# An adaLN-conditioned attention and MLP block: the order of the opening

## Chip, cores and metric

One core of one Trainium2 chip. The metric is the device time of one execution in microseconds (us), lower is better. The runs of the kernel before have a median of 171.88 us.

## What is computed

x has 8 batches of 256 tokens and 128 channels, all in float32. Cut to what matters:

```python
def _adaln(x, c, ...):
    sc = silu(c)
    shift = sc @ shift_w.T + shift_b
    scale = clip(sc @ scale_w.T + scale_b + 1.0, 0.1, 10.0)
    norm = maximum(linalg.norm(x, axis=-1, keepdims=True) * C ** -0.5, EPS)
    return x / norm * norm_w * scale[:, None, :] + shift[:, None, :]

def _attention(x, attention_mask, ...):          # 16 heads of 8 channels
    q, k, v = ...                                # x @ qkv_w.T, by heads
    attn = einsum('bhnd,bhmd->bhnm', q, k) * 8 ** -0.5
    attn = where(mask == 0, -inf, attn); attn = where(all_inf, 0.0, attn)
    return (softmax(attn) @ v) @ proj_w.T + proj_b

x = x + _attention(_adaln(x, c, ...), mask, ...)
x = x + _mlp(_adaln(x, c, ...), ...)             # silu(x1) * x2 @ w2.T + b2
```

## The kernel before

The program is written by hand, engine by engine: each engine has its list of instructions, and semaphores join them. An instruction waits for the semaphores named ahead of it, and everything behind it on the same engine waits with it. SP issues most of the DMAs, POOL some.

Channels lie on the 128 partitions, the 2048 tokens along the free axis. The tokens are taken in five pieces (PIECES, line 49): piece 0 is batch 0, piece 1 batch 1, pieces 2 to 4 two batches each. In the opening every piece e goes through these steps:

- ACT squares x (square, line 851), PE multiplies by a matrix of 1/128 (mean_square, line 561), ACT takes logarithm and exponential (inverse_norm, line 867), DVE multiplies x with the result (norm, line 1116), ACT scales by the gain and adds the shift of the batch (shifted, line 873). That is h.
- The gain and the shift come from the condition: exponential on ACT (line 921), three operations on DVE (lines 1081 to 1087), two matmuls (scale_and_shift, line 544), four operations on DVE (gains, line 1098).
- PE makes q and k of the piece (query and key, lines 573 and 585) and, for pairs of batches, the values (values, line 596). q and k are split into three bfloat16 parts: ACT makes the first (lines 883 and 893), DVE the rest (lines 1125 and 1133), DVE or POOL the second and third parts.
- The parts go by DMA into rows of q_stack and k_stack: six row transfers for q and six for k for each piece (Q_PARTS and K_PARTS, lines 37 and 38, say which part goes into which slot). SP issues the q rows of pieces 0 and 1 (first_stacks, line 354), POOL their k rows (first_k_stack, line 475). Further rows hold the additive mask of each batch (mask_rows, line 342) and ones (ones_rows, line 337).

Both stacks are filled with constants first: DVE fills k_stack 0 and 1 and q_stack 0 (lines 1074 to 1079), ACT q_stack 1 (line 918). Which batches have any valid key is found by the flags: DVE (flags, line 1089), PE (flags_by_channel, line 550) and a copy on DVE (line 1235), whose result ACT needs for the first part of k.

Then comes one long loop over p (line 809) of 64 units, 8 for each batch, a unit being two heads. In step p PE makes the scores of unit p (query_scores, line 619) and, eight steps later (LEAD), those of the transposed kind that ACT exponentiates (key_scores, line 685, and line 1016). DVE takes the maxima of unit p from the first kind (maxima, line 1158). The banks of the first kind form a ring of three, which DVE drains. Between the scores stand the steps of pieces 2 to 4 at fixed p, by tables (PRE_Q to PRE_REST_K, lines 56 to 61): query(2) at p = 1, key(2) at 2, values(1) at 3 and so on; on DVE norm(3) at 0, norm(4) and the rest of q of piece 2 at 2, the rest of k of piece 2 at 3. ACT has its opening in one list (lines 918 to 954) ahead of the first exponential. Behind the loop comes the MLP.

keep_clock(n) (line 555) is n matmuls whose result nobody reads. PE's opening is:

```python
            keep_clock(WARM[0])
            mean_square(0)
            scale_and_shift()
            flags_by_channel()
            mean_square(1)
            keep_clock(WARM[1])
            query(0)
            key(0)
            query(1)
            key(1)
            mean_square(2)
            values(0)
            mean_square(3)
            mean_square(4)
```

## Time and profile before

| | |
|---|---|
| timed runs | 170.59 and 173.17 us, median 171.88 us |
| profiled execution | 169.94 us, its span 168.0 us |
| PE busy | 146.6 us, 87% of the span |
| DVE busy | 141.4 us, 84% |
| ACT busy | 133.7 us, 80% |
| POOL busy | 83.6 us, 50% |
| granted TensorE clock | 1.0 (2.4 GHz) |

Times in the rows are from the span's start. PE is TensorE's matmuls, PEld its weight loads, DVE VectorE, ACT ScalarE, POOL GpSimd, SPq the queue on which SP issues its DMAs. L351 is line 351 of the kernel before. A row of the order of time gives start, duration, engine, line, operation, out<-in, partitions x elements of both, how many instructions are merged, and, in brackets, idle time of the engine ahead of it and what ended it. A float32 matmul shows as two instructions.

### The profile page before, as it was taken

How to read it: one execution, taken by the hardware profiler on the slowest of the kernel's cores; microseconds unless marked ns; L12 is line 12 of the kernel's file. 1: busy time of each engine (PE TensorE's matmuls, PEld its weight loads, DVE VectorE, ACT ScalarE, POOL GpSimd, SP SyncE). 2: the span in 40 equal slices, each digit the busy share in tenths (PEclk: the TensorE clock that was granted, in tenths of full speed). 3: DMA queues.
4: the chain of work that ended last, by engine and by line, in shares of the span. 5: the costliest groups of instructions: out<-in, count | busy, mean ns of one | idle time of the engine just before them, and what ended most of it. 6: DMA issues, size and time to landing. Idle time of an engine off the chain costs nothing.

```text
span 168.0 us, 3688 instructions
## 1 busy us (share of the span) xinstructions
PE 146.6 (87%) x1312; PEld 74.4 (44%) x1312; DVE 141.4 (84%) x236; ACT 133.7 (80%) x249; POOL 83.6 (50%) x135
## 2 busy tenths in 40 slices
PE   7878787969799999899889899897989999998992
PEld 7654233524234333233333343331316866785870
DVE  8866899899899999887999797994455999959992
ACT  8489866988698998978999878999778764897740
POOL 8429957494475624651365650356000665426660
PEclk9999999999999999999999999999999999999999
DMA  3867551646203455321031130120210300010103
GB/s 94 228 231 220 151 156 40 190 134 201 56 4 102 122 167 147 111 77 52 2 101 32 47 86 6 63 66 4 74 53 0 122 7 2 0 62 0 62 4 125
DMA packets 15336, 14.28 MB, mean 85 GB/s; under 512 B 2718, under 2 KB 14422, under 8 KB 15318
## 3 DMA queue, kind: packets, MB, share of 16 engines
q1 hardware_dynamic: 13910, 13.12, 26.0%
q0 software_dynamic: 1408, 0.93, 2.1%
q8 instruction: 11, 0.18, 0.5%
q14 instruction: 7, 0.06, 0.1%
HBM read 4.34 MB, written 3.15 MB: 45 GB/s over the span
## 4 chain that ended last, share of the span: by engine, by line
PE 39%; DVE 18%; ACT 15%; issue 12%; DMA 7%; POOL 6%; SPq 1%; DVEq 0%; ACTq 0%; POOLq 0%
ACT p_exp L1016 11%; PE bank L722 11%; DVE neg_max L1165 8%; PE bank L635 7%; POOL gated_lo L538 6%; PE bank L701 5%; DMA q_stack<-max_rows 2%; DMA o_num<-o_rows 2%; PE bank L666 2%; PE bank L675 2%; PE bank L772 2%; PE bank L582 1%; DMA q_stack<-parts 1%; DVE k_stack L1075 1%; PE bank L774 1%
## 5 line engine op out<-in xcount | busy, mean ns | idle before, releaser
L1165 DVE TENSOR_REDUCE neg_max<-bank 128x2 f32<-128x512 f32 x128 | 81.7, 687 | 7.2 <-PE bank L635 6.5
L1016 ACT ACTIVATE p_exp<-bank 128x512 f32<-128x512 f32 x128 | 69.3, 594 | 10.3 <-PE bank L701 9.2
L722 PE MATMUL bank<-p_exp,v_all 128*25 128x256 f32 x512 | 40.3, 388 | 0.5
L635 PE MATMUL bank<-k_stack,q_stack 62*128 62x256 bf16 x256 | 25.2, 272 | 7.4 <-DVE neg_max L1165 4.9
L538 POOL TENSOR_TENSOR gated_lo<-rs,gated_hi 128x512 fp32r<-128x512 f32 x14 | 18.4, 1316 | 26.4 <-ACT gated_hi L1045 25.2
L701 PE MATMUL bank<-q_stack,k_stack 64*128 64x256 bf16 x256 | 25.1, 270 | 5.6 <-ACT p_exp L1016 4.7
L515 POOL DMA_DIRECT2D q_stack<-max_rows x32 | 17.8, 557 | 19.4 <-ACT max_rows L965 14.9
L635 PEld LDWEIGHTS bank<-k_stack,q_stack 62*128 62x128 bf16 x256 | 8.3, 94 | 32.5 <-DVE neg_max L1165 27.9
L701 PEld LDWEIGHTS bank<-q_stack,k_stack 64*128 64x128 bf16 x256 | 11.1, 94 | 13.9 <-ACT p_exp L1016 8.4
L722 PEld LDWEIGHTS bank<-p_exp,v_all 128*25 128x25 f32 x512 | 9.4, 102 | 15.7 <-ACT p_exp L1016 7.9
L499 POOL CAST max_parts<-neg_max 128x16 bf16<-128x16 f32 x16 | 3.2, 198 | 23.6 <-DVE neg_max L1165 23.6
L1045 ACT ACTIVATE gated_hi<-rs 128x512 fp32r<-128x512 f32 x14 | 8.8, 629 | 6.1 <-DVE rs L1298 6.1
L772 PE MATMUL bank<-h_hi,w_parts 128*128 128x512 f32 x32 | 13.1, 408 | 0.5 <-DVE rs L1298 0.3
L1290 DVE SCALAR_TENSOR_TENSOR xn<-bank,small_sb,h 128x512 f32<-128x512 f32 x16 | 11.9, 743 | 1.1 <-ACT h L1052 1.1
L774 PE MATMUL bank<-h_hi,w_parts 128*128 128x512 f32 x32 | 12.5, 391 | 0.0
L1298 DVE SCALAR_TENSOR_TENSOR rs<-bank,small_sb,xn 128x512 f32<-128x512 f32 x16 | 12.0, 751 | 0.6
L773 PE MATMUL bank<-h_lo,w_parts 128*128 128x512 f32 x32 | 12.5, 390 | 0.0
L1052 ACT ACTIVATE h<-bank,small_sb 128x512 f32<-128x512 f32 x16 | 10.9, 680 | 1.5 <-PE bank L774 1.5
L479 POOL DMA_DIRECT2D k_stack<-parts x12 | 6.6, 558 | 5.4 <-ACT parts L899 5.4
L439 POOL TENSOR_TENSOR parts<-rest,parts 128x512 bf16<-128x512 f32 (+1 forms) x8 | 8.1, 1040 | 0.0
L772 PEld LDWEIGHTS bank<-h_hi,w_parts 128*128 128x128 f32 x32 | 6.0, 188 | 4.0 <-issue 1.8
L774 PEld LDWEIGHTS bank<-h_hi,w_parts 128*128 128x128 f32 x32 | 6.0, 188 | 1.3
(116 smaller groups left out, 216.9 us busy)
## 6 DMA issues: line engine op xcount, KB each, us to landing
q_stack<-parts SPq DMA_DIRECT2D x18, 128.0 KB
k_stack<-parts SPq DMA_DIRECT2D x18, 128.0 KB
o_rows<-o_sb SPq DMA_DIRECT2D x8, 256.0 KB, 2.1
o_den<-o_rows SPq DMA_DIRECT2D x8, 128.0 KB, 3.1
o_num<-o_rows SPq DMA_DIRECT2D x8, 128.0 KB, 3.3
out_t<-o_num SPq DMA_DIRECT2D x8, 128.0 KB, 1.9
back<-back_w SPq DMA_DIRECT2D x1, 832.0 KB, 8.5
x_sb<-x_t SPq DMA_DIRECT2D x3, 256.0 KB, 5.8
```

The lines of the kernel that those rows point to most:

```text
L515: pool.dma_start(q_stack[first:first + 2, c % STACKS, q0:q0 + 4, at * N:(at + 1) * N], max_rows[G * r:G * (r + 1), k % 2, :]).then_inc(s_m ...
L538: nc.gpsimd.tensor_tensor(gated_lo[:, n % GB, :], gated[:, n % GB, :], gated_hi[:, n % GB, :].bitcast(F32), ALU.subtract).then_inc(s_gated ...
L635: mm = nc.tensor.matmul(scores[r][:, t * N:(t + 1) * N], q_stack[rows, c % STACKS, g, at + t * 128:at + (t + 1) * 128], k_stack[rows, c % ...
L701: mm = nc.tensor.matmul(bank[:, RING + (v + r) % RING, t * N:(t + 1) * N], k_stack[rows, c % STACKS, g, at + t * 128:at + (t + 1) * 128], ...
L722: mm = nc.tensor.matmul(bank[32 * j:32 * j + V_WINDOW, 6 + b % 2, half * N:(half + 1) * N], v_all[:, b, t, :, :].rearrange("p h w -> p (h ...
L772: nc.tensor.matmul(out, w_hi, h2_hi[:, c, :], start=True, stop=False)
L773: nc.tensor.matmul(out, w_hi, h2_lo[:, c, :], start=False, stop=False)
L774: nc.tensor.matmul(out, w_lo, h2_hi[:, c, :], start=False, stop=True).then_inc(s_w1, 1)
L1016: nc.scalar.activation(p_exp[:, u % 4, par, :, :], bank[:, RING + v % RING, :].rearrange("p (t q) -> p t q", t=KT), ACT.Exp, scale=D ** -0 ...
L1165: nc.vector.tensor_reduce(out=neg_max[:, k % 2, :, par, g], in_=bank[:, n % RING, :].rearrange("p (t k) -> p t k", t=KT), axis=AX.X, op=AL ...
L1290: nc.vector.scalar_tensor_tensor(out=silu[:, n % 2, :], in0=bank[:, first, :], scalar=vec[:, V_B1 + m:V_B1 + m + 1], in1=sig_x1[:, n % 2, ...
L1298: nc.vector.scalar_tensor_tensor(out=gated[:, n % GB, :], in0=bank[:, first + 1, :], scalar=b1, in1=silu[:, n % 2, :], op0=ALU.add, op1=AL ...
```

## The change

PE takes the scale and shift matmuls as before, but the flags only behind mean_square(1), and mean_square(3), values(0) and mean_square(4) behind the scores of units 0, 1 and 2. ACT starts with the exponential of the condition, squares piece 1 only behind inverse_norm(0), fills q_stack 1 in two halves, and takes inverse_norm(1) behind shifted(0) and square(3) and values(0) later. ACT issues the last q row and the last k row of batch 0, SP one more k row of it (slot 5), POOL the other four. DVE fills k_stack 1 behind the condition and takes norm(0) ahead of the gains; the additive mask comes right behind them; norm(3) and norm(4) move from p = 0 and 2 to p = 1 and 3. On SP the weights are loaded ahead of piece 1, the mask behind it. POOL makes its last constants when the condition is ready. keep_clock stands in four places (8, 2, 3, 4) in place of two (8, 6).

```diff
--- before.py
+++ after.py
@@ -22,7 +22,7 @@
 NC = TOK // CH
 BC = CH // N
 KT = N // 128
-WARM = (8, 6)
+WARM = (8, 2, 3, 4)
 VW = D + 1
 V_AT = 16
 V_WINDOW = V_AT + VW
@@ -37,12 +37,14 @@
 Q_PARTS = [0, 0, 0, 1, 1, 2]
 K_PARTS = [0, 1, 2, 0, 1, 0]
 SLOTS = len(Q_PARTS)
+LAST_Q, LAST_K, SHARED_K = Q_PARTS.index(2), K_PARTS.index(2), SLOTS - 1
 PITCH = 8
 HEAD_ROWS = D * PITCH
 ROW_MASK = 55
 ROW_MAX = 62
 STACK_DMAS = 2 * SLOTS + BC
-FIRST_DMAS = SLOTS + 1
+FIRST_DMAS = (SLOTS + 3, SLOTS + 1)
+FIRST_K_DMAS = (SLOTS - 2, SLOTS)
 STACKS = 3
 HALVES = 2 * B
 UNITS = B * G
@@ -55,8 +57,9 @@
 TINY = float(2 ** -63)
 PRE_Q = (-1, -1, 1, 4, 8)
 PRE_K = (-1, -1, 2, 6, 8)
-PRE_V = (-1, 3, 5, 7)
-PRE_NORM = (-1, -1, -1, 0, 2)
+PRE_V = (1, 3, 5, 7)
+PRE_MEAN = (-1, -1, -1, 0, 2)
+PRE_NORM = (-1, -1, -1, 1, 3)
 PRE_REST_Q = (-1, -1, 2, 5, 8)
 PRE_REST_K = (-1, -1, 3, 7, 9)
 
@@ -327,15 +330,15 @@
 
             load_x(0)
             sp.dma_start(small_sb[:, :], small).then_inc(s_in, 16)
-            sp.dma_start(mask_sb[:, :], mask).then_inc(s_in_mask, 16)
             sp.dma_start(front[:, :], front_w).then_inc(s_wa, 16)
             load_x(1)
+            sp.dma_start(mask_sb[:, :], mask).then_inc(s_in_mask, 16)
             for e in range(2, NP):
                 load_x(e)
             sp.dma_start(back[:, :], back_w).then_inc(s_wb, 16)
 
             def ones_rows(i):
-                sp.wait_ge(s_fill_q[i], 1)
+                sp.wait_ge(s_fill_q[i], 2 if i == 1 else 1)
                 sp.dma_start(q_stack[ROW_MASK:C:HEAD_ROWS, i, :, :],
                              ones_row[:, :].unsqueeze(1).to_broadcast([1, 2 * G, CH])).then_inc(s_ones[i], 16)
 
@@ -352,9 +355,12 @@
                                      parts[:, PART_BUFFERS[e], side, j, at]).then_inc(s_stack[e], 16)
 
             def first_stacks(b):
-                for j in range(3):
+                for j in range(3 if b else 2):
                     sp.wait_ge((s_part0, s_split, s_last)[j][0], b + 1)
                     part_rows(b, j, q_stack, 0, Q_PARTS)
+                    if b == 0 and j == 0:
+                        sp.wait_ge(s_part0[1], 1)
+                        sp.dma_start(k_stack[SHARED_K:C:PITCH, 0, :, 0:N], parts[:, 0, 1, 0, 0:N]).then_inc(s_stack[0], 16)
 
             def stacks_of(e, j):
                 if j == 0:
@@ -385,7 +391,7 @@
                                  s_or[c] if c < NC - 1 else s_last_den[at], 16)
                 sp.dma_start(o_num[:, c, at * N:(at + 1) * N], rows[:, 0:D, :]).then_inc(s_or[c], 16)
 
-            sp.wait_ge(s_const, 7)
+            sp.wait_ge(s_const, 6)
             ones_rows(0)
             sp.wait_ge(s_fill_k[0], 1)
             sp.wait_ge(s_mask, 5)
@@ -414,15 +420,17 @@
         @block.gpsimd
         def _(pool):
             nc.gpsimd.memset(mean_w[:, :], 1.0 / C).then_inc(s_const, 1)
+            nc.gpsimd.memset(eye8[:, :], 0.0).then_inc(s_const, 1)
             nc.gpsimd.memset(ident[:, :], 0.0).then_inc(s_const, 1)
-            nc.gpsimd.memset(eye8[:, :], 0.0).then_inc(s_const, 1)
-            pool.wait_ge(s_const, 3)
+            pool.wait_ge(s_const, 2)
             nc.gpsimd.affine_select(out=eye8[:, :], in_=eye8[:, :], compare_op=ALU.not_equal, fill=1.0, base=0,
                                     pattern=[[-1, B]], channel_multiplier=1).then_inc(s_const, 1)
+            nc.gpsimd.memset(ones[:, :], 1.0).then_inc(s_const, 1)
+            pool.wait_ge(s_const, 3)
+            pool.wait_ge(s_cond, 3)
+            nc.gpsimd.memset(ones_row[:, :], 1.0).then_inc(s_const, 1)
             nc.gpsimd.affine_select(out=ident[:, :], in_=ident[:, :], compare_op=ALU.not_equal, fill=1.0, base=0,
                                     pattern=[[-1, C]], channel_multiplier=1).then_inc(s_const, 1)
-            nc.gpsimd.memset(ones[:, :], 1.0).then_inc(s_const, 1)
-            nc.gpsimd.memset(ones_row[:, :], 1.0).then_inc(s_const, 1)
             nc.gpsimd.memset(zero_row[:, :], 0.0).then_inc(s_const, 1)
             heads = v_all.rearrange("p b t h w -> p (b t h) w")
             nc.gpsimd.memset(heads[:, :, D:VW], 1.0).then_inc(s_const, 1)
@@ -475,11 +483,11 @@
             def first_k_stack(b, j):
                 pool.wait_ge((s_part0, s_split, s_last)[j][1], b + 1)
                 for slot in range(SLOTS):
-                    if K_PARTS[slot] == j:
+                    if K_PARTS[slot] == j and not (b == 0 and slot == SHARED_K):
                         pool.dma_start(k_stack[slot:C:PITCH, 0, :, b * N:(b + 1) * N],
                                        parts[:, 0, 1, j, b * N:(b + 1) * N]).then_inc(s_first_k[b], 16)
 
-            for j in range(3):
+            for j in range(2):
                 first_k_stack(0, j)
             first_k_stack(1, 0)
             for i in range(2):
@@ -548,7 +556,7 @@
                 nc.tensor.matmul(bank[:, 0, B:2 * B], shift_w, cond[:, :], start=True, stop=True).then_inc(s_small, 1)
 
             def flags_by_channel():
-                pe.wait_ge(s_const, 6)
+                pe.wait_ge(s_const, 5)
                 pe.wait_ge(s_mask, 3)
                 nc.tensor.matmul(bank[:, 1, 0:B], ones[:, :], any_diag[:, :], start=True, stop=True).then_inc(s_small, 1)
 
@@ -621,9 +629,9 @@
                 c, at = b // BC, (b % BC) * N
                 if u % G == 0 and (b < BC or b % BC == 0):
                     e = piece_of(b)
-                    pe.wait_ge(s_stack[e], 16 * (FIRST_DMAS if b < BC else STACK_DMAS))
+                    pe.wait_ge(s_stack[e], 16 * (FIRST_DMAS[b] if b < BC else STACK_DMAS))
                     if b < BC:
-                        pe.wait_ge(s_first_k[b], 16 * SLOTS)
+                        pe.wait_ge(s_first_k[b], 16 * FIRST_K_DMAS[b])
                     if b % BC == 0 and c < STACKS:
                         pe.wait_ge(s_ones[c], 16)
                     if b == 0:
@@ -795,21 +803,25 @@
             keep_clock(WARM[0])
             mean_square(0)
             scale_and_shift()
+            keep_clock(WARM[1])
+            mean_square(1)
+            keep_clock(WARM[2])
             flags_by_channel()
-            mean_square(1)
-            keep_clock(WARM[1])
             query(0)
             key(0)
+            keep_clock(WARM[3])
             query(1)
             key(1)
             mean_square(2)
-            values(0)
-            mean_square(3)
-            mean_square(4)
             for p in range(UNITS + LEAD):
                 u = p - LEAD
                 if p < UNITS:
                     query_scores(p)
+                for e in range(3, NP):
+                    if p == PRE_MEAN[e]:
+                        mean_square(e)
+                if p == PRE_V[0]:
+                    values(0)
                 if u >= 0:
                     key_scores(u)
                 for e in range(2, NP):
@@ -817,7 +829,7 @@
                         query(e)
                     if p == PRE_K[e]:
                         key(e)
-                    if p == PRE_V[e - 1]:
+                    if p == PRE_V[e - 1] and e > 1:
                         values(e - 1)
                 if u == LAG:
                     zero_outputs()
@@ -884,8 +896,8 @@
                 c, at = piece_columns(e)
                 if e == NP - 1:
                     for i in range(BC):
-                        act.wait_ge(s_stack[i], 16 * FIRST_DMAS)
-                        act.wait_ge(s_first_k[i], 16 * SLOTS)
+                        act.wait_ge(s_stack[i], 16 * FIRST_DMAS[i])
+                        act.wait_ge(s_first_k[i], 16 * FIRST_K_DMAS[i])
                 act.wait_ge(s_qk, 2 * e + 1)
                 nc.scalar.activation(parts[:, PART_BUFFERS[e], 0, 0, at], bank[:, QK_BANKS[e][0], at],
                                      ACT.Copy).then_inc(s_part0[0], 1)
@@ -905,39 +917,45 @@
                                      bank[:, V_BANKS[c], :].rearrange("p (b t h d) -> p b t h d", b=BC, t=KT, h=H),
                                      ACT.Copy).then_inc(s_v_out, 1)
 
-            def fill_q(c):
+            def fill_q(c, first=0, count=G):
                 act.wait_ge(s_words, 2)
-                nc.scalar.activation(words_of(q_stack[:, c, :, :].rearrange("p g t -> p (g t)")),
-                                     words[:, 1:2].unsqueeze(2).to_broadcast([C, 4, CH]), ACT.Copy).then_inc(s_fill_q[c], 1)
+                nc.scalar.activation(words_of(q_stack[:, c, first:first + count, :].rearrange("p g t -> p (g t)")),
+                                     words[:, 1:2].unsqueeze(2).to_broadcast([C, count // 2, CH]),
+                                     ACT.Copy).then_inc(s_fill_q[c], 1)
 
             def fill_k(c):
                 act.wait_ge(s_words, 1)
                 nc.scalar.activation(words_of(k_stack[:, c, :, :].rearrange("p g t -> p (g t)")),
                                      words[:, 0:1].unsqueeze(2).to_broadcast([C, 4, CH]), ACT.Copy).then_inc(s_fill_k[c], 1)
 
-            fill_q(1)
-            square(0)
             act.wait_ge(s_in, 16)
             nc.scalar.activation(sig[:, :], c_sb, ACT.Exp, scale=-1.0).then_inc(s_sig, 1)
+            square(0)
+            fill_q(1, 0, G // 2)
             act.wait_ge(s_words, 3)
+            inverse_norm(0)
             square(1)
-            inverse_norm(0)
-            inverse_norm(1)
+            fill_q(1, G // 2, G // 2)
             act.wait_ge(s_shift, 1)
             act.wait_ge(s_gain, 3)
             shifted(0)
-            square(2)
+            inverse_norm(1)
             first_part_q(0)
             first_part_k(0)
             shifted(1)
-            square(3)
+            square(2)
+            act.wait_ge(s_last[0], 1)
+            act.dma_start(q_stack[LAST_Q:C:PITCH, 0, :, 0:N], parts[:, 0, 0, 2, 0:N]).then_inc(s_stack[0], 16)
+            act.wait_ge(s_last[1], 1)
+            act.dma_start(k_stack[LAST_K:C:PITCH, 0, :, 0:N], parts[:, 0, 1, 2, 0:N]).then_inc(s_stack[0], 16)
             first_part_q(1)
             first_part_k(1)
+            square(3)
             square(4)
             inverse_norm(2)
-            values(0)
             inverse_norm(3)
             shifted(2)
+            values(0)
             inverse_norm(4)
             shifted(3)
             first_part_q(2)
@@ -1071,12 +1089,14 @@
             nc.vector.memset(words[:, 1:2], 0.0).then_inc(s_words, 1)
             nc.vector.memset(words[:, 2:3], TINY).then_inc(s_words, 1)
             dve.wait_ge(s_words, 2)
-            for c in range(2):
+
+            def fill_k(c):
                 nc.vector.tensor_copy(words_of(k_stack[:, c, :, :].rearrange("p g t -> p (g t)")),
                                       words[:, 0:1].unsqueeze(2).to_broadcast([C, 4, CH])).then_inc(s_fill_k[c], 1)
-                if c == 0:
-                    nc.vector.tensor_copy(words_of(q_stack[:, c, :, :].rearrange("p g t -> p (g t)")),
-                                          words[:, 1:2].unsqueeze(2).to_broadcast([C, 4, CH])).then_inc(s_fill_q[0], 1)
+
+            fill_k(0)
+            nc.vector.tensor_copy(words_of(q_stack[:, 0, :, :].rearrange("p g t -> p (g t)")),
+                                  words[:, 1:2].unsqueeze(2).to_broadcast([C, 4, CH])).then_inc(s_fill_q[0], 1)
 
             dve.wait_ge(s_in, 16)
             dve.wait_ge(s_sig, 1)
@@ -1086,13 +1106,15 @@
             dve.wait_ge(s_cond, 2)
             nc.vector.tensor_tensor(cond[:, :], c_sb, sig[:, :], ALU.mult).then_inc(s_cond, 1)
 
-            def flags():
+            def valid_flags():
                 dve.wait_ge(s_in_mask, 16)
                 nc.vector.tensor_scalar(valid[:, :], mask_sb[:, :], 0.0, None, ALU.not_equal).then_inc(s_mask, 1)
                 dve.wait_ge(s_mask, 1)
                 nc.vector.tensor_reduce(out=any_valid[:, :], in_=valid[:, :], axis=AX.X, op=ALU.max).then_inc(s_mask, 1)
+
+            def flags_on_diagonal():
                 dve.wait_ge(s_mask, 2)
-                dve.wait_ge(s_const, 5)
+                dve.wait_ge(s_const, 4)
                 nc.vector.tensor_scalar(any_diag[:, :], eye8[:, :], any_valid[:, :], None, ALU.mult).then_inc(s_mask, 1)
 
             def gains():
@@ -1228,13 +1250,15 @@
                                                    scalar=vec[:, V_B2:V_B2 + 1], in1=y[:, c, at:at + N],
                                                    op0=ALU.add, op1=ALU.add).then_inc(s_out, 1)
 
-            flags()
+            fill_k(1)
+            valid_flags()
+            norm(0)
             gains()
-            norm(0)
+            flags_on_diagonal()
+            added_to_masked()
             dve.wait_ge(s_small, 2)
             nc.vector.tensor_copy(any_all[:, :], bank[:, 1, 0:B]).then_inc(s_any, 1)
             norm(1)
-            added_to_masked()
             rest_of_q(0)
             second_part(0, 0)
             rest_of_k(0)
```

## Rows read from the trace of the kernel before

**Rows 1.** The chain that ended last, first 40 us: start, us, what.
```profile
14.35 2.43 DMA q_stack<-parts
...
16.82 0.44 PE bank L635 x4
```

**Rows 2.** Order of time on SP's queue, first 17 us.
```profile
10.00 1.07 SPq L344 DMA_DIRECT2D k_stack<-mask_add  x2
11.12 6.44 SPq L351 DMA_DIRECT2D q_stack<-parts  x10
```

**Rows 3.** Order of time on ACT, first 14 us.
```profile
2.03 1.91 ACT L910 ACTIVATE q_stack<-words 128x2048 f32<-128x2048 f32 x1
...
5.50 0.42 ACT L857 ACTIVATE sq<-x_sb 128x256 f32<-128x256 f32 x1 [1.16 <-DMA x_sb<-x_t]
5.83 0.46 ACT L870 ACTIVATE rs<-bank,words 128x256 f32<-128x256 f32 x1
6.32 0.42 ACT L865 ACTIVATE rs<-rs 128x256 f32<-128x256 f32 x1
...
8.80 0.58 ACT L880 ACTIVATE h<-xn,shift,gain 128x256 f32<-128x256 f32 x1
...
10.18 0.38 ACT L890 ACTIVATE parts<-bank 128x256 bf16<-128x256 f32 x1 [0.27 <-PE bank L582]
```

**Rows 4.** Order of time on DVE, 14 to 36 us.
```profile
21.51 0.68 DVE L1130 TENSOR_TENSOR rest<-bank,parts 128x512 f32<-128x512 f32 x1
...
24.68 1.28 DVE L1165 TENSOR_REDUCE neg_max<-bank 128x2 f32<-128x512 f32 x2
```

**Rows 5.** Order of time on PE, first 20 us.
```profile
0.99 3.79 PE L558 MATMUL bank<-mean_w 128*128 128x128 f32 x16 [0.99 <-POOL mean_w L416]
4.57 0.96 PE L570 MATMUL bank<-sq,mean_w 128*128 128x256 f32 x2
...
7.77 1.50 PE L558 MATMUL bank<-mean_w 128*128 128x128 f32 x12
...
11.62 0.70 PE L582 MATMUL bank<-h,front 128*128 128x256 f32 x2 [1.05 <-ACT h L880]
...
14.34 1.88 PE L570 MATMUL bank<-sq,mean_w 128*128 128x512 f32 x4
```

**Rows 6.** Order of time on ACT, 14 to 36 us.
```profile
15.45 0.67 ACT L870 ACTIVATE rs<-bank,words 128x512 f32<-128x512 f32 x1
16.15 0.63 ACT L865 ACTIVATE rs<-rs 128x512 f32<-128x512 f32 x1
16.69 1.08 ACT L880 ACTIVATE h<-xn,shift,gain 128x256 f32<-128x256 f32 x2
...
20.17 0.57 ACT L890 ACTIVATE parts<-bank 128x512 bf16<-128x512 f32 x1
```

**Rows 7.** Order of time on DVE, first 14.5 us.
```profile
4.46 0.85 DVE L1083 TENSOR_SCALAR sig<-sig 128x8 f32<-128x8 f32 x1
...
6.73 0.21 DVE L1100 TENSOR_SCALAR gain<-bank,small_sb 128x8 f32<-128x8 f32 x1
...
7.32 0.42 DVE L1122 SCALAR_TENSOR_TENSOR xn<-rs,x_sb 128x256 f32<-128x256 f32 x1
...
11.98 0.75 DVE L1155 TENSOR_TENSOR parts<-rest,parts 128x256 bf16<-128x256 f32 x2
```

**Rows 8.** Line 351 in the first 40 us: ns min/median/max, first and last start.
```profile
L351 SPq DMA_DIRECT2D q_stack<-parts x23: 532/599/817, 11.1 to 38.5; - x23
```

**Rows 9.** Order of time on PE, 14 to 36 us.
```profile
18.00 0.39 PE L635 MATMUL bank<-k_stack,q_stack 62*128 62x256 bf16 x4 [0.79 <-DVE neg_max L1165]
18.32 1.13 PE L582 MATMUL bank<-h,front 128*128 128x512 f32 x2
```

**Rows 10.** Order of time on POOL, first 11 us.
```profile
1.02 1.18 POOL L418 MEMSET eye<- 8x8 f32 x1
...
4.76 0.52 POOL L425 MEMSET ones_row<- 1x512 bf16 x1
```

**Rows 11.** The page: granted TensorE clock in 40 equal slices, in tenths.
```profile
PEclk9999999999999999999999999999999999999999
```

## The prediction

> **What bounds the kernel now.** I read the chain that ended last first, cut to the first 40 us, then each engine's instructions in order of time over the opening and the first scores. The chain shows that the last thing ahead of the first scores is a row transfer: the sixth q row of batch 0 is issued by SP at 14.35 and lands 2.43 later, and the scores start at 16.82 [rows 1]. SP issues ten rows in 6.44 us, 0.644 each, and starts at 11.12, right behind two mask rows that end at 11.07 [rows 2]. So the first scores stand at T0 = S + 5 x 0.644 + 2.43 + 0.05 = S + 5.70, with S the start of the first q row. S hangs on the first part of q of batch 0 (10.18), and that on h of batch 0 (8.80), both on ACT [rows 3].
>
> From the first maxima on, DVE is the bound: maxima and the steps of the later pieces between them run back to back, with no idle time marked, up to maxima(4) at 24.68 [rows 4]. DVE finds its inputs ready there because PE and ACT made the means and inverse norms of pieces 3 and 4 while PE waited for the rows (PE from 14.34, ACT from 15.45) [rows 5, 6].
>
> The profiled execution took 169.94 us, 168.0 of it the span; the two timed runs have a median of 171.88. I add the same shift to both. A measurement of this kernel can tell about 2%, 3.4 us.
>
> **The opening, term by term.** Mean(0) keeps its place behind the eight keep_clock steps, which hold PE from 0.99 to about 4.6, and ends at 4.57 + 0.96 = 5.53 [rows 5]. The logarithm of piece 0 then starts at 5.55 in place of 5.83, as ACT no longer squares piece 1 first. Logarithm and exponential take 6.32 + 0.42 - 5.83 = 0.91 [rows 3], so they end at 6.46. ACT goes on with square(1), 0.33 to the next start (5.50 to 5.83), and half of the q fill, 0.95 of 1.91 [rows 3]; with the overlap of neighbours it is free for h at 7.65. On DVE norm(0) now stands ahead of the gains: 6.50, 0.42 long, then four gain operations, 0.59 from their first start to the next operation's (6.73 to 7.32) [rows 7], so the gains end at 7.5. Shifted(0) starts at 7.65, 1.15 sooner. From h to the first part of q it took 10.18 - 8.80 = 1.38; logarithm and exponential of piece 1 now lie in that stretch on ACT, 0.58 + 0.91 = 1.49 with h, less some 0.1 of overlap. So the first part of q starts at 9.0 and ends at 9.4. The additive mask follows the gains on DVE, three operations of some 0.25, so it is there at 8.3 and the two mask rows (1.07 [rows 2]) are issued by 9.4 too. S = 9.45.
>
> SP still issues six rows for batch 0 (three q, the shared k row, two q); ACT takes the last q and k rows, POOL four k rows in place of six. Thus T0 = 9.45 + 5.70 = 15.15, 1.67 sooner. ACT's two rows wait for DVE's third parts, which ended 2.55 behind the start of the first part of q (10.18 to 11.98 + 0.75) [rows 3, 7]: 11.55. No row shows ACT issuing a transfer: nothing is the lower bound, 0.82 each the upper, SP's longest [rows 8]; I take SP's 0.644. The second is then issued from 11.85 and lands at 14.3, before SP's. It delays ACT's work for batch 1 and piece 2: first parts, two squares, logarithm and exponential end near 15.9, and ACT is wanted again at T0 + 1.43 = 16.6. So this costs nothing up to 0.7 and one for one beyond.
>
> Hidden: the three more keep_clock steps (0.25 each, two of twelve in 1.50 [rows 5]) stand where PE waits for h. The mask loaded later and the weights loaded sooner meet a PE that is busy until 5.5 either way. Batch 1's rows are wanted only at the ninth unit. The matmuls taken from ahead of the scores save nothing, since PE waited for rows there.
>
> **The first scores, where the change gives it back.** Mean(3) now stands behind the scores of unit 0 on PE, mean(4) behind those of unit 2. But ACT's order still has inverse_norm(3) ahead of shifted(2), and inverse_norm(4) ahead of shifted(3) and the first part of q of piece 2. PE's query(2) stands ahead of the scores of unit 2, and DVE's rest of q of piece 2 ahead of maxima(3). So there is one chain, none of it beside other work.
> T0; scores to the next matmul 0.32 (18.00 to 18.32) [rows 9]; mean(3) to its logarithm 1.11 (14.34 to 15.45) [rows 5, 6]; logarithm 0.70, exponential 0.54, h(2) 1.08 [rows 6], 0.05 to PE: query(2) at T0 + 3.80. Query(2) 1.13 [rows 9]: scores(2) at T0 + 4.93. Again 0.32, 1.11, 0.70, 0.54, 1.08: first part of q of piece 2 at T0 + 8.68, 0.57 long [rows 6], so its rest on DVE at T0 + 9.28. From that rest to maxima(4) it took 24.68 - 21.51 = 3.17 [rows 4], and the same four steps (rest of q, maxima(3), rest of k, norm(4)) lie between them now, in another order: maxima(4) at T0 + 12.45. With T0 = 15.15 that is 27.6 against 24.68: **2.9 us later**.
> DVE gets its idle time there: about 1 us ahead of maxima(2), over 2.5 ahead of the rest of q. Behind it every order is as before, and what ACT owes DVE next (piece 3's first part of q) has about 1 us in hand. I see nothing that takes the 2.9 back. Sum: 169.94 + 2.9 = 172.8 for a profiled execution, 171.88 + 2.9 = **174.8** for the median.
>
> **Rivals.**
> *POOL holds DVE up in the opening.* While POOL ran its constants, DVE's 128x8 addition took 0.85 and ended at 5.31, just behind POOL's ones_row (5.28); the first gain operation, of the same size, took 0.21 [rows 7, 10]. Conversely POOL's 8x8 memset took 1.18, up to the end of DVE's first fill. The change puts POOL's last constants behind the condition, beside the second k fill, the flags and the gains. One such wait costs 0.65, two 1.3, straight into T0: 175.4 to 176.1. Against it: POOL's steps there are few, and the fill on ACT hides the first 0.1.
> By the Trainium skill (SBUF — State Buffer, "SBUF: two separate sides") the port pair that these two engines share is locked for a whole instruction by whichever starts first, and the other stands still. The rows above agree, and that rule is this rival.
> *PE starts the scores slow.* Query(1) and key(1) follow h(1) near 10.5 and mean(2) ends near 12.6, so PE now pauses some 2.6 us. The granted clock is 1.00 (2.4 GHz) in all slices [rows 11], yet the first 16 keep_clock matmuls took 0.237 each and twelve later ones 0.125 [rows 5], 0.11 more per 128 columns. Mean(3) at that rate costs 0.9, with the scores 1.1: 175.9; if it holds through query(2) and mean(4), 3.1: 177.9. Against it: query(1) after a pause of 1.05 took the usual 0.70 [rows 5].
> By the Trainium skill (TensorE: Matmul & The Clock Gate, "HAM oscillation — how this bites in real kernels") a PE that waits for transfers can drop to half its clock and start the next burst there. The slow first matmuls agree for a PE that had done nothing yet; no row shows it later.
> *The three queues do more than I say (the other side).* If issues on SP, ACT and POOL at once stop costing 0.644 each, all rows land one issue and some 2.4 or less behind 9.45: T0 = 12.0 to 12.5, maxima(4) at 24.5 to 24.9 as now, 171.7 to 172.1: not slower. It decides once the last row is issued by 9.8. Against it: six of the twelve rows stay on SP, whose ten issues before filled 6.44 us without a gap [rows 2].
>
> **How the numbers follow.** Forecast 0.55 (T0 14.8 to 15.8, 174.4 to 175.5), POOL 0.18, slow PE 0.10, queues 0.07, something unnamed 0.10, half of it a gain of over 2%. Slower by over 2% starts at 175.3: all of POOL and slow PE and 0.15 of the forecast, 0.43. Within 2%: 0.40 of the forecast, the queues, half of the unnamed: 0.52. Faster 0.05. A range that leaves out about a tenth at either end is 172.0 to 177.5.
>
> **What would show it.** First scores at about 15.2; shifted(0) at 7.65; DVE idle ahead of maxima(2) and, longer, ahead of the rest of q of piece 2, released by ACT; the logarithm of piece 4 near T0 + 6.4 = 21.5; maxima(4) near 27.6. Wrong if the logarithms of pieces 3 and 4 start before the scores, if maxima(4) starts by 25, or if the stages behind it take over a microsecond less than now.

## The result, and the profile after

The changed kernel takes 176.63 us, median of 11 runs (174.88 to 179.76), against 171.34 for the kernel before, median of 10 (170.54 to 173.17). The ratio is 1.0267, 95% interval 1.0209 to 1.0324. Ratios here and below leave out executions that were disturbed, so they aren't always the quotient of the medians.

The profiled execution took 175.58 us with a span of 173.8, against 169.94 and 168.0 before: the span is 5.8 longer. The mean granted clock is 0.961; before it was 1.00 in all slices [rows 11]. The page's row of the granted clock, in slices of 4.3 us:

```profile
PEclk9996597599999999999999999999999999999999
```

Two dips: one at the first scores, one some 14 us later. Then the chain that ended last, with starts and durations in us. It has the pieces of [rows 1], and behind them what the prediction called the one chain:

```profile
9.50 0.62 SPq L354
...
12.93 2.54 DMA q_stack<-parts
...
15.52 0.61 PE bank L643 x4
16.13 2.00 PE bank L578 x2
...
18.67 2.00 PE bank L615 x8
20.68 1.44 PE bank L590 x2
...
22.44 1.07 PE bank L578 x2
...
23.54 0.70 ACT rs L882
...
24.80 1.07 ACT h L892 x2
25.87 0.49 ACT parts L902
...
26.38 0.69 DVE rest L1152
```

The first scores (15.52) come 1.30 sooner than the 16.82 of [rows 1]. Behind them stand mean(3) (16.13), query(2) (20.68), mean(4) (22.44), the logarithm of piece 4 (23.54), h of piece 3 (24.80), the first part of q of piece 2 (25.87), its rest (26.38): the order that the prediction drew. One piece is another: ahead of query(2) stands values(0) on PE (18.67), where the prediction had ACT's steps up to h of piece 2; those ended at 20.51, only 0.17 sooner. And mean(3), values(0) and query(2) are long. Of PE in order of time:

```profile
11.50 1.02 PE L578 MATMUL bank<-sq,mean_w 128*128 128x512 f32 x2
15.52 0.61 PE L643 MATMUL bank<-k_stack,q_stack 62*128 62x256 bf16 x4 [3.00 <-DMA q_stack<-parts]
16.06 2.07 PE L578 MATMUL bank<-sq,mean_w 128*128 128x512 f32 x2
...
20.55 1.57 PE L590 MATMUL bank<-h,front 128*128 128x512 f32 x2
...
22.37 1.13 PE L578 MATMUL bank<-sq,mean_w 128*128 128x512 f32 x2
...
27.82 0.39 PE L643 MATMUL bank<-k_stack,q_stack 62*128 62x256 bf16 x4 [2.05 <-DVE neg_max L1187]
```

The same mean of 512 columns takes 1.02 ahead of the pause, 2.07 behind a pause of 3.00, and 1.13 once the dip is over. The windows say that this is the granted clock (window, length, busy time and count of PE, PEld, DVE, ACT and POOL, granted clock, share of the DMA engines, GB/s):

```profile
13.00:14.00 1.00, 0.00 (x0) 0.00 (x0) 0.90 (x3) 1.00 (x4) 0.31 (x1) 1.00 0.80 234
...
15.00:16.00 1.00, 0.48 (x4) 0.13 (x4) 0.30 (x1) 0.64 (x2) 0.98 (x3) 0.50 0.69 201
...
21.00:22.00 1.00, 1.00 (x2) 0.06 (x1) 0.00 (x0) 0.35 (x1) 1.00 (x2) 0.76 0.00 0
...
30.00:35.00 5.00, 4.42 (x20) 2.68 (x20) 3.74 (x8) 3.06 (x4) 3.67 (x6) 0.50 0.34 92
```

It falls to 0.50, the lower of the two levels (1.2 GHz), while PE stands idle for the rows (the window from 14 has 0.82), is on its way back in the window from 21, and falls once more just behind the pause of 2.05 ahead of 27.82. On ACT, in order of time:

```profile
7.70 0.60 ACT L892 ACTIVATE h<-xn,shift,gain 128x256 f32<-128x256 f32 x1 [0.33 <-DVE gain L1129]
...
11.34 0.61 ACTq L948 DMA_DIRECT2D q_stack<-parts  x1
12.00 0.60 ACTq L950 DMA_DIRECT2D k_stack<-parts  x1
...
18.17 0.69 ACT L882 ACTIVATE rs<-bank,words 128x512 f32<-128x512 f32 x1 [2.50 <-PE bank L578]
```

H of batch 0 starts 1.10 sooner than in [rows 3], and ACT now issues two rows; the logarithm of piece 3, at 15.45 in [rows 6], waits 2.50 for PE. On DVE the places of [rows 4]:

```profile
22.48 1.29 DVE L1187 TENSOR_REDUCE neg_max<-bank 128x2 f32<-128x512 f32 x2 [1.89 <-PE bank L643]
26.38 0.69 DVE L1152 TENSOR_TENSOR rest<-bank,parts 128x512 f32<-128x512 f32 x1 [2.62 <-ACT parts L902]
...
29.57 1.28 DVE L1187 TENSOR_REDUCE neg_max<-bank 128x2 f32<-128x512 f32 x2
```

Maxima(4) start at 29.57 in place of 24.68. What follows them to the span's end takes 173.8 - 29.57 = 144.2, against 168.0 - 24.68 = 143.3 before. So 4.9 of the 5.8 us are lost by 29.57, and 0.9 behind it, where the second dip lies.

### The profile page after: what moved, and what is told of

Read it like the earlier page. It is cut to its first block, busy times and chain, and to the rows that moved or that the text cites. A ratio compares the mean times of both kernels' runs of the same rounds, so it can differ in the third digit from the quotient of the medians.

```text
span 173.8 us, 3702 instructions
## 1 busy us (share of the span) xinstructions
PE 152.3 (88%) x1318; PEld 77.5 (45%) x1318; DVE 140.9 (81%) x236; ACT 133.4 (77%) x250; POOL 83.4 (48%) x133
## 3 DMA queue, kind: packets, MB, share of 16 engines
HBM read 4.34 MB, written 3.15 MB: 43 GB/s over the span
## 4 chain that ended last, share of the span: by engine, by line
PE 43%; ACT 18%; issue 11%; DVE 11%; POOL 6%; DMA 6%; SPq 2%; DVEq 0%; ACTq 0%; POOLq 0%
ACT p_exp L1034 11%; PE bank L730 11%; PE bank L643 8%; PE bank L709 6%; POOL gated_lo L546 5%; DVE neg_max L1187 4%; DMA q_stack<-max_rows 3%; PE bank L615 3%; PE bank L674 2%; PE bank L683 2%; PE bank L578 2%; PE bank L780 2%; SPq L354 2%; DMA q_stack<-parts 1%; PE bank L590 1%
## 5 line engine op out<-in xcount | busy, mean ns | idle before, releaser
L643 PE MATMUL bank<-k_stack,q_stack 62*128 62x256 bf16 x256 | 26.0, 280 | 9.4 <-DVE neg_max L1187 4.4
L523 POOL DMA_DIRECT2D q_stack<-max_rows x32 | 17.8, 557 | 19.5 <-ACT max_rows L983 14.5
L447 POOL TENSOR_TENSOR parts<-rest,parts 128x512 bf16<-128x512 f32 (+1 forms) x8 | 8.6, 1095 | 0.0
L780 PEld LDWEIGHTS bank<-h_hi,w_parts 128*128 128x128 f32 x32 | 6.0, 187 | 4.0 <-issue 1.8
L487 POOL DMA_DIRECT2D k_stack<-parts x10 | 5.5, 556 | 4.3 <-ACT parts L911 4.3
L566 PE MATMUL bank<-mean_w 128*128 128x128 f32 x34 | 6.2, 347 | 1.0 <-POOL eye L423 1.0
```

The source lines that it names most:

```text
L523: pool.dma_start(q_stack[first:first + 2, c % STACKS, q0:q0 + 4, at * N:(at + 1) * N], max_rows[G * r:G * (r + 1), k % 2, :]).then_inc(s_m ...
L643: mm = nc.tensor.matmul(scores[r][:, t * N:(t + 1) * N], q_stack[rows, c % STACKS, g, at + t * 128:at + (t + 1) * 128], k_stack[rows, c % ...
L780: nc.tensor.matmul(out, w_hi, h2_hi[:, c, :], start=True, stop=False)
```

## The experiments

Each ratio is to the kernel before, timed beside it on the same chip. My theory was two losses in a row: the order (a chain through PE, ACT and DVE) and the clock (PE's pause). The rivals were that one of them does it all, or that a third part of the change takes its share. All diffs but e8's are against the changed kernel.

**e1_warm_gap** gives PE idle matmuls in the pause, into a bank that is free there.

```diff
             mean_square(2)
+            keep_clock(10, 2)
```

> The changed kernel with ten more keep_clock steps behind mean_square(2), to fill PE's pause ahead of the first scores (12.5 to 15.5); nothing else. Theory (two costs: the order puts means 3 and 4 into one chain, and the pause halves PE's clock): first scores still near 15.5, granted clock 1.0 from there on, mean(3) about 1.1 in place of 2.1, maxima(4) near 28.0 in place of 29.6, the time 1 to 2 us under the changed kernel and still 3 to 4 over the kernel before. Rival, the clock is all of it: maxima(4) near 24 and the time at the kernel before or under it. Rival, the order is all of it: no change from the changed kernel.

1.0244 (1.0159 to 1.0328), not to be told from the changed kernel's 1.0267. PE in its profile, then DVE:

```profile
12.63 2.40 PE L566 MATMUL bank<-mean_w 128*128 128x128 f32 x20
15.83 0.39 PE L643 MATMUL bank<-k_stack,q_stack 62*128 62x256 bf16 x4 [0.81 <-DMA q_stack<-parts]
16.15 1.12 PE L578 MATMUL bank<-sq,mean_w 128*128 128x512 f32 x2
...
26.53 0.51 PE L643 MATMUL bank<-k_stack,q_stack 62*128 62x256 bf16 x4 [2.05 <-DVE neg_max L1188]
26.96 2.07 PE L590 MATMUL bank<-h,front 128*128 128x512 f32 x2
```

```profile
25.09 0.69 DVE L1153 TENSOR_TENSOR rest<-bank,parts 128x512 f32<-128x512 f32 x1 [2.61 <-ACT parts L903]
...
28.27 1.28 DVE L1188 TENSOR_REDUCE neg_max<-bank 128x2 f32<-128x512 f32 x2
```

With the pause cut to 0.81, mean(3) takes 1.12, and maxima(4) come 28.27 - 15.83 = 12.44 behind the first scores: the prediction's 12.45. The long wait for ACT stays. But PE's next pause is the same 2.05, and the clock now falls there: the clock alone is not the cure.

**e2_warm_both** adds `keep_clock(7, 3)` behind values(1) to e1, for that second pause.

> As the run before, and seven more keep_clock steps behind values(1) in step p = 3, where PE pauses a second time (25.8 to 27.8) and the clock fell again from 28 to 35. Theory: clock 1.0 throughout, the shift at maxima(4) of 3.3 stays the shift of the end: 2 to 2.5 us under the changed kernel, some 3 over the kernel before (ratio 1.017 to 1.021). Rival, the second slow stretch hides beside DVE: the same time as the run before.

1.0213 (1.0138 to 1.0289), not to be told from e1. In its profiled execution the last row landed 4.05 after its issue, the scores started at 17.09, and the clock fell behind a pause of 2.07 all the same. So the ratio shows no gain over e1. But two of its timed executions kept the clock almost whole (mean granted clock 0.998 and 0.99) and still took 174.24 and 175.07 us, 3.1 and 4.0 over the kernel before: with hardly a dip, about what the forecast gave the chain (2.9) remains. Two executions suggest it, they don't prove it.

**e3_act_order** leaves PE as changed and puts the steps of piece 2 ahead on ACT.

```diff
-            inverse_norm(3)
             shifted(2)
+            inverse_norm(3)
             values(0)
-            inverse_norm(4)
-            shifted(3)
             first_part_q(2)
+            shifted(3)
+            inverse_norm(4)
```

> The changed kernel with ACT's list alone in another order: shifted(2) ahead of inverse_norm(3), the first part of q of piece 2 and shifted(3) ahead of inverse_norm(4). PE's pause stays. Theory: the chain from mean(4) to the rest of q of piece 2 is cut; DVE's wait of 2.6 ahead of that rest falls under 0.5, maxima(4) near 27.4 in place of 29.6, the time 1.5 to 2.5 us under the changed kernel, the slow clock still there. Rival (the clock is all of it): maxima(4) within 0.5 of 29.6 and the time unchanged.

1.0162 (1.0041 to 1.0283), an interval that overlaps the changed kernel's; what it did is read from DVE:

```profile
22.69 1.29 DVE L1187 TENSOR_REDUCE neg_max<-bank 128x2 f32<-128x512 f32 x2 [2.36 <-PE bank L643]
23.90 0.68 DVE L1152 TENSOR_TENSOR rest<-bank,parts 128x512 f32<-128x512 f32 x1
...
27.95 1.28 DVE L1187 TENSOR_REDUCE neg_max<-bank 128x2 f32<-128x512 f32 x2
```

The scores start at 15.52 as in the changed kernel, the wait of 2.62 for ACT is gone, and maxima(4) start 1.62 sooner. What is left is PE at half its clock, from about 16.7 to 23.5 in this execution: DVE still waits 2.36 for it.

**e5_order_and_warm** has the edits of e1 and e3 together.

> The changed kernel with both cures at once: ACT's list in the other order and the ten keep_clock steps behind mean_square(2); means 3 and 4 stay behind the scores of units 0 and 2. Theory (the loss is these two things and no third): clock 1.0 to 28 us, no wait of DVE over 1 us ahead of the rest of q of piece 2, maxima(4) at 24.0 to 25.0, the time within 0.7% of the kernel before (ratio 0.993 to 1.005), where one cure alone stood at 1.024 and 1.016. Rival (a third cost, such as two transfers issued by ACT or POOL's constants): maxima(4) as said but the time over 1.01.

0.9974 (0.9934 to 1.0015). Alone the two cures take 1.0267 to 1.0244 and to 1.0162, together to 0.9974. The scores start at 15.29, maxima(4) at 24.94, in an execution whose clock stayed at 1.00 up to 36 us. So order and clock together are the 2.7% that the change is slower than the kernel before. They are not all that the loop's part costs: from the first scores to maxima(4) it is 9.65 here, against 24.68 - 16.82 = 7.86 before, and that eats what the opening gained. Either cure alone leaves much of it: in e1 the clock falls 11 us later, in e3 DVE waits for a slow PE.

**e8_loop_only** is the kernel before with the loop's part of the change alone: means 3 and 4 behind the scores of units 0 and 2, values(0) behind those of unit 1, their steps on ACT later.

```diff
-PRE_V = (-1, 3, 5, 7)
-PRE_NORM = (-1, -1, -1, 0, 2)
+PRE_V = (1, 3, 5, 7)
+PRE_MEAN = (-1, -1, -1, 0, 2)
+PRE_NORM = (-1, -1, -1, 1, 3)
...
             mean_square(2)
-            values(0)
-            mean_square(3)
-            mean_square(4)
...
```

> The kernel before with one part of the change alone: means 3 and 4 and values(0) behind the scores of units 0, 2 and 1, norm(3) and norm(4) at p = 1 and 3, ACT's square(3) and values(0) later; opening and queues as before. Theory: the first scores stay at 16.8, PE pauses over 3 us ahead of them, the clock falls; maxima(4) 12.45 behind the first scores at full clock, up to 14.1 at the slow one: 29.3 to 30.9; the time 4.5 to 7 us over the kernel before (ratio 1.026 to 1.041), more than the whole change. Rival (the loss is in the opening): under 1.01.

1.0428 (1.0382 to 1.0475), a little above what was expected of it. Its PE:

```profile
16.60 0.61 PE L636 MATMUL bank<-k_stack,q_stack 62*128 62x256 bf16 x4 [3.01 <-DMA q_stack<-parts]
17.13 2.07 PE L571 MATMUL bank<-sq,mean_w 128*128 128x512 f32 x2
```

Maxima(4) start at 31.02. So all of the loss, and more, comes from the loop's part, with the same pause and the same long mean; the opening gives some 1.5% back (1.0267 against 1.0428).

**e4_means_first** is the converse: the changed opening, with means 3 and 4 and values(0) ahead of the scores again.

```diff
-PRE_NORM = (-1, -1, -1, 1, 3)
+PRE_NORM = (-1, -1, -1, 0, 2)
...
             mean_square(2)
+            values(0)
+            mean_square(3)
+            mean_square(4)
...
```

(Square(3) and values(0) on ACT go back with them.)

> The changed kernel with means 3 and 4 and values(0) ahead of the first scores again, and norm(3) and norm(4), square(3) and values(0) of ACT in the places of the kernel before; the rest of the opening and the three queues as changed. Theory: PE has no pause over 1 us, clock 1.0, first scores at 15.5 to 16.0, maxima(4) at 23.4 to 23.9, the time 0.8 to 1.3 us under the kernel before (ratio 0.992 to 0.995). Rival (ACT issuing transfers or the other moves of the opening cost time as well): at the kernel before or over it.

0.9962 (0.9916 to 1.0009), and maxima(4) at 24.10. PE shows why not more:

```profile
14.36 1.96 PE L578 MATMUL bank<-sq,mean_w 128*128 128x512 f32 x4 [0.95 <-DVE rest L1160]
16.24 0.39 PE L643 MATMUL bank<-k_stack,q_stack 62*128 62x256 bf16 x4
```

Mean(3) waits 0.95 for its bank, which DVE reads for the rest of k of batch 1, and the means, not the rows, now hold the scores (16.24 in place of 15.52).

**e6_means_first_bank** is e4 with mean(3) in another bank, which is free sooner.

```diff
-MEAN_BANKS = [3, 4, 3, 4, 7]
+MEAN_BANKS = [3, 4, 3, 5, 7]
...
-                    pe.wait_ge(s_rest[1], 2)
+                    pe.wait_ge(s_rest[0], 1)
```

> The kernel with the means ahead of the scores again and the rest of the opening as changed, and mean 3 in bank 5 in place of bank 4, so that it need not wait for the rest of k of batch 1. Theory: there the scores waited for PE, which ended mean(4) at 16.2, and not for rows; now PE is done by 15.4 and the rows (15.5) end last, maxima(4) at 23.3 to 23.6, 0.5 to 0.8 us less than with bank 4: ratio 0.991 to 0.994. Rival: rows land later than PE is done anyway, nothing gained over bank 4 (0.996).

0.9969 (0.9926 to 1.0012): the scores start at 15.64 as meant, but the gain that I expected isn't there. Its ACT and its PE:

```profile
11.70 0.61 ACTq L947 DMA_DIRECT2D q_stack<-parts  x1
12.36 0.86 ACTq L949 DMA_DIRECT2D k_stack<-parts  x1
13.27 0.38 ACT L900 ACTIVATE parts<-bank 128x256 bf16<-128x256 f32 x1 [1.48 <-issue]
...
17.42 1.08 ACT L890 ACTIVATE h<-xn,shift,gain 128x256 f32<-128x256 f32 x2
```

```profile
15.64 0.39 PE L643 MATMUL bank<-k_stack,q_stack 62*128 62x256 bf16 x4
...
18.55 1.12 PE L590 MATMUL bank<-h,front 128*128 128x512 f32 x2 [0.99 <-ACT h L890]
```

ACT issues two row transfers for 1.5 us ahead of batch 1's first part, everything behind moves, and PE waits 0.99 for h of piece 2.

**e7_queues_back** is e6 with SP and POOL issuing all the rows of batch 0, six each, as before the change.

```diff
-FIRST_DMAS = (SLOTS + 3, SLOTS + 1)
-FIRST_K_DMAS = (SLOTS - 2, SLOTS)
+FIRST_DMAS = (SLOTS + 1, SLOTS + 1)
+FIRST_K_DMAS = (SLOTS, SLOTS)
...
-            act.wait_ge(s_last[0], 1)
-            act.dma_start(q_stack[LAST_Q:C:PITCH, 0, :, 0:N], parts[:, 0, 0, 2, 0:N]).then_inc(s_stack[0], 16)
-            act.wait_ge(s_last[1], 1)
-            act.dma_start(k_stack[LAST_K:C:PITCH, 0, :, 0:N], parts[:, 0, 1, 2, 0:N]).then_inc(s_stack[0], 16)
...
```

> As the run before, with the row transfers of batch 0 on two queues as in the kernel before: SP six q rows, POOL six k rows, ACT none. Theory: SP has six issues either way, so the first scores stay within 0.3 us and the time within 0.2% of the run before; ACT is free 1.2 us sooner, which nothing wants. Rival (three queues bring the first scores forward): first scores 0.6 us or more later, time 0.3% up or more.

I had expected no difference to e6. It is **0.9866** (0.9827 to 0.9904), below the kernel before and the changed one, and apart from e6's interval. ACT and PE:

```profile
11.69 0.37 ACT L897 ACTIVATE parts<-bank 128x256 bf16<-128x256 f32 x1
...
15.87 1.08 ACT L887 ACTIVATE h<-xn,shift,gain 128x256 f32<-128x256 f32 x2
```

```profile
15.58 0.39 PE L640 MATMUL bank<-k_stack,q_stack 62*128 62x256 bf16 x4 [0.18 <-issue]
...
17.07 1.12 PE L587 MATMUL bank<-h,front 128*128 128x512 f32 x2
```

The scores start within 0.06 of e6's: the third queue bought nothing there. The first part is 1.58 sooner (11.69 against 13.27), h of piece 2 1.55 sooner, and query(2) waits for nothing; maxima(4) are at 23.43, against 24.47 in e6. In e6's chain that ended last ACT's two issues stand with 0.53 and 0.86. So the rival that e4 named, ACT's issues, holds. It is shown for 1.04 of the 1.6 us between the two spans (168.3 and 166.7); the rest lies behind maxima(4), where e6's clock fell to 0.50 from 37 to 40 us and e7's did not, and no run says whether the issues bring that too. By the Trainium skill (DMA: Bandwidth & Descriptors, "Issuing engines are not separate DMA queues") issuing on several engines saves only the sequencer's time for the issue. The pair agrees, and adds who pays: ACT gave 0.61 and 0.86 us of its own in order.

**e9_change_two_queues** takes the same queue part out of the changed kernel.

> The whole change, with the row transfers of batch 0 on two queues again (SP six q rows, POOL six k rows, ACT none). In the kernel with the means ahead of the scores that was worth 1% (0.9969 to 0.9866), because ACT was free 1.2 us sooner for piece 2. Theory: here the chain through means 3 and 4 hides it, as the prediction has it: norm(2) of DVE 1.2 to 1.5 us sooner, but the first scores within 0.3 of 15.5 and maxima(4) within 0.5 of 29.6; ratio to the kernel before 1.022 to 1.030, as the change. Rival (ACT's issues cost as much here): ratio 1.015 to 1.018.

1.0314 (1.0258 to 1.0370), a little above what was expected and overlapping the changed kernel's interval. The rival, that ACT's issues cost a per cent there too, falls. Its profiled execution showed two other things, on DVE and on PE:

```profile
6.49 0.40 DVE L1104 TENSOR_SCALAR mask_sb<-mask_sb 8x256 f32<-8x256 int32 x1 [1.10 <-DMA mask_sb<-mask]
...
28.77 1.28 DVE L1180 TENSOR_REDUCE neg_max<-bank 128x2 f32<-128x512 f32 x2
```

```profile
16.32 0.40 PE L640 MATMUL bank<-k_stack,q_stack 62*128 62x256 bf16 x4 [3.14 <-DMA q_stack<-parts]
16.65 1.13 PE L575 MATMUL bank<-sq,mean_w 128*128 128x512 f32 x2
```

The mask landed late and held norm(0) and the gains, so the scores start 0.8 later than in the changed kernel. And behind a pause of 3.14 PE ran on at full clock: maxima(4) are at T0 + 12.45. The clock fell only from about 28 on, and twice (to 35, and from 42 to 49): from maxima(4) to the end it took 147.1.

## Why the prediction was right, and where it wasn't

**The direction and the place: right.** The opening gives 1.30 of the 1.67 us that were forecast, the chain behind the first scores takes them back and more. S was 9.50 for 9.45, shifted(0) 7.70 for 7.65. T0 was 15.52 for 15.15: besides the 0.05 in S, the five issues ahead of the sixth took 12.93 - 9.50 = 3.43 in place of 5 x 0.644 = 3.22, and the row landed 2.54 after its issue, not 2.43. The measured 176.63 is outside 174.4 to 175.5, the forecast's own stretch; the range of 172.0 to 177.5 holds it because it was drawn for the rivals too.

**The chain's price at full clock: right.** T0 + 12.45 was worked out from rows of before alone; e1 gives 12.44, e9 12.45. The two waits of DVE lie where they were expected, in the changed kernel 1.89 ahead of maxima(2) (forecast: about 1; at full clock 1.44 in e1, 1.66 in e9) and 2.62 ahead of the rest of q (over 2.5). e3 takes the second away by ACT's order alone, as its cause demands.

**The step that failed: the clock.** The prediction gave "PE starts the scores slow" a chance of 0.10, because query(1) had run at its usual 0.70 behind a pause of 1.05 [rows 5]. That row could not speak for a pause three times as long. The pause was 3.00 (the prediction said 2.6), and maxima(4) came at T0 + 14.05. The 1.60 over 12.45 is nearly all PE: scores to the logarithm of piece 3 took 18.17 - 15.52 = 2.65, not 1.43, and query(2) 1.44 in place of 1.13, with values(0) ahead of it until 20.68. The rival's time, 175.9 to 177.9, holds the measured 176.63; the forecast's 174.8 is 1.8 below it. By the Trainium skill (TensorE: Matmul & The Clock Gate, "HAM oscillation — how this bites in real kernels") a PE that waits for transfers can drop to half its clock and start its next burst there. The 0.50 in the window from 15 to 16, behind a wait for row transfers, agrees; e9, at 1.00 behind a longer wait (3.14), does not.

**Nothing takes it back: right, but not the whole.** The prediction had every step behind maxima(4) as before. It left out that DVE's new wait makes PE wait too: 2.05 ahead of 27.82, in the changed kernel as in e1, and the clock falls there a second time. The sum of the span is then 0.37 (T0) + 2.9 (forecast) + 1.6 (first dip) + 0.9 (behind maxima(4)) = 5.8. That the 0.9 is the second dip is argued from its place and from DVE's short waits for scores there; no run took that dip away alone, and e4, at 1.00 throughout, took 167.9 - 24.10 = 143.8 for the same stretch, so up to 0.5 can come without a dip.

**ACT's two issues: free, but only beside the chain.** They took 0.61 and 0.60 against the 0.644 taken, and cost nothing in the changed kernel: from the first scores to maxima(4) it is 12.45 without them (e9) and 12.44 with them (e1), both without the first dip. The slack that the prediction counted on, up to T0 + 1.43, is there only because mean(3) stands behind the scores: ACT idles 2.50 ahead of the logarithm of piece 3. Where the chain is gone, e6 with them and e7 without are 1% apart.

**The mask loaded later: hidden in most profiles, with no margin.** Of the nine profiles with the new opening DVE waited for it in two: 0.41 in e1, where the operation behind the wait still ended at 6.22 as in the changed kernel, and 1.10 in e9, where shifted(0) came 0.67 later (8.37 against 7.70).

**POOL: there, and offset by luck.** The rival was half right. POOL's ones_row and DVE's first flag operation both got longer:

```profile
4.34 1.47 POOL L431 MEMSET ones_row<- 1x512 bf16 x1 [0.87 <-DVE cond L1107]
```

```profile
5.27 0.95 DVE L1111 TENSOR_SCALAR mask_sb<-mask_sb 8x256 f32<-8x256 int32 x1
```

Against 0.52 [rows 10] and, for the flag operation before, 0.45. It reached shifted(0): DVE could have taken norm(0) when the inverse norm ended, at 6.13, but took it at 6.60, behind the flags, and ACT, done with q_stack at 7.37, waited 0.33 for the gains. That shifted(0) was still only 0.05 late is mostly because mean(0) took 0.60, not 0.96, in this execution, which brought the inverse norm 0.33 sooner than the forecast's 6.46: two misses that cancel. In e6 and e7 mean(0) took 1.06, the inverse norm ended at 6.66, and norm(0) followed at 6.68 and 6.69: there the hold is covered. The queues rival fell: SP's six issues took their 0.6 to 0.8 each.

## What to carry to other kernels

Work that stands where an engine waits anyway is not free to move: behind the wait it joins the path, and the place that it leaves can become a pause behind which the next burst runs at half the clock. When a step moves on one engine, move its neighbours in every other engine's order with it (here ACT's list takes away DVE's wait of 2.62, and with the pause filled as well 1.0267 becomes 0.9974). Before an in-order compute engine is made to issue transfers, ask what stands behind them; what comes early enough here is SP and POOL alone (0.9866).

## What the runs showed of the hardware that was not expected

- The clock doesn't follow the pause's length alone. It fell at pauses of 3.00 (the changed kernel), 3.01 (e8), 2.72 (e3) and 2.05 (the second one, and e1), in e6 even behind two of 1.13 and 0.99, and stayed at 1.00 behind one of 3.14 (e9). What decides between these executions stays open.
- A dip has no fixed price. The kernel before took 170.87 us in an execution with a mean granted clock of 0.977 and 171.49 in one with 1.00; in the changed kernel the first dip cost 1.60 on the chain. That the place of the dip makes the difference is argued, not shown.
- A POOL memset of a single partition and DVE's small operations seem to hold each other up. POOL's began at 4.34, 1.02 ahead of the end of DVE's fill (4.14 + 1.22 = 5.36), and ended at 5.81; DVE's flag operation began at 5.27 and ended at 6.22. In e1 it began at 5.78, when POOL was all but done, took 0.44, and ended at 6.22 as well; in e9 it began at 6.49, behind the memset, and took 0.40. No run tried this by itself.
- A row transfer issued by ACT takes 0.60 to 0.86 of ACT's own time, as on SP (0.599 median, 0.817 at most [rows 8]).
